# Cross-attention on one core: interleaved query columns, a shorter key ring, and two moves in the order of work

**Profiler page.** The page is one execution under the profiler, slowest core; times in us unless marked ns, Lnnn a source line. Parts: engine busy times, 40 slices in busy tenths (PEclk is TensorE's granted clock), DMA queues, the critical chain, the costliest instruction groups (busy, mean ns, idle before and its releaser), DMA issues.

```text
span 2632.5 us, 37371 instructions
## 1 busy us (share of the span) xinstructions
PE 2526.2 (96%) x13125; PEld 1843.3 (70%) x13125; DVE 1621.9 (62%) x2964; ACT 1716.9 (65%) x3830; POOL 408.0 (15%) x564
## 2 busy tenths in 40 slices
PE   8999999999999947999999999999999999999997
PEld 8999999999999933455655556556555555556554
DVE  3131111111111138899898898898998998899881
ACT  3131222121211127999999999999999999999992
POOL 0000000000000012122122132132132221222210
PEclk9999999999999968999999999999999999999998
DMA  9473333232323246566666667566576666666641
GB/s 231 126 237 128 116 113 125 102 127 101 126 98 125 77 108 133 107 137 139 130 140 140 126 142 143 121 147 142 115 153 140 118 149 142 120 144 146 121 100 54
DMA packets 287618, 341.25 MB, mean 130 GB/s; under 512 B 89406, under 2 KB 181694, under 8 KB 287430
## 3 DMA queue, kind: packets, MB, share of 16 engines
q1 hardware_dynamic: 234032, 275.93, 46.7%
q10 hardware_dynamic: 53398, 62.93, 7.4%
HBM read 186.71 MB, written 83.89 MB: 103 GB/s over the span
## 4 chain that ended last, share of the span: by engine, by line
PE 54%; ACT 4%; DVE 4%; issue 2%; DMA 1%; SPq 0%; DVEq 0%
PE st_ps L808 11%; PE m_ps L843 11%; PE s_ps L794 11%; PE m_ps L866 11%; PE o_ps L822 10%; ACT probs L913 2%; ACT s_ps L921 2%; DVE negmax L977 1%; DVE neglse L1010 1%; DVE neglse L1005 0%; DVE neglse L1008 0%; DVE small L984 0%; DMA small<-in_group_rows 0%; DMA qpack<-q_out 0%; DVE kpack L963 0%
## 5 line engine op out<-in xcount | busy, mean ns | idle before, releaser
L921 ACT ACTIVATE s_ps<-s_ps,negmax 128x427 f32<-128x427 f32 x1280 | 764.5, 604 | 74.1 <-DVE small L984 74.0
L977 DVE TENSOR_REDUCE negmax<-s_ps 128x2 f32<-128x854 f32 x640 | 665.3, 1039 | 126.7 <-PE s_ps L794 124.9
L913 ACT ACTIVATE probs<-st_ps 128x1024 f32<-128x1024 f32 x640 | 662.2, 1035 | 74.4 <-PE st_ps L808 66.4
L794 PE MATMUL s_ps<-kpack,qpack 96*128 96x512 f32 x1280 | 426.2, 415 | 39.1 <-ACT s_ps L921 32.8
L464 PE MATMUL v_ps<-w_split,ctx_split 128*128 128x320 f32 (+2 forms) x3072 | 453.7, 309 | 1.4 <-DVE w_split L386 1.4
L464 PEld LDWEIGHTS v_ps<-w_split,ctx_split 128*128 128x128 f32 (+2 forms) x3072 | 451.4, 186 | 2.4 <-DVE w_split L386 1.7
L447 PE MATMUL k_ps<-ctx_split,w_split 128*128 128x428 f32 (+2 forms) x2280 | 428.0, 349 | 4.5 <-DVE ctx_split L386 4.5
L808 PE MATMUL st_ps<-qpack,kpack 104*128 104x512 f32 x1280 | 419.1, 409 | 13.7 <-ACT probs L913 12.0
L447 PEld LDWEIGHTS k_ps<-ctx_split,w_split 128*128 128x128 f32 x2280 | 410.2, 189 | 19.8 <-DVE ctx_split L386 4.8
L794 PEld LDWEIGHTS s_ps<-kpack,qpack 96*128 96x128 f32 x1280 | 230.1, 191 | 227.1 <-issue 115.6
L391 DVE TENSOR_TENSOR k_out<-k_ps,k_out 128x427 fp32r<-128x427 f32 (+2 forms) x97 | 56.1, 578 | 530.8 <-ACT k_out L287 530.8
(11 more groups left out here) (54 smaller groups left out, 1460.5 us busy)
## 6 DMA issues: line engine op xcount, KB each, us to landing
kpack<-kT SPq DMA_DIRECT2D x240, 256.0 KB, 5.4
qpack<-q_out SPq DMA_DIRECT2D x240, 256.0 KB, 5.7
kT<-k_out ACTq DMA_DIRECT2D x160, 217.5 KB, 2.2
ctx_split_raw<-in_ctxT SPq DMA_DIRECT2D x128, 214.0 KB, 4.4
xs_raw<-in_xT SPq DMA_DIRECT2D x80, 256.0 KB, 5.8
out<-in_xT SPq DMA_DIRECT2D x80, 256.0 KB, 6.2
out_yT<-out SPq DMA_DIRECT2D x80, 256.0 KB, 3.4
v_ip_rows<-v_out ACTq DMA_DIRECT2D x48, 320.0 KB
```

The lines of the kernel that those rows point to most:

```text
L794: last = nc.tensor.matmul(s_ps[:, n % 2, z, :], qpack[0:ROWS_S, r, j, t * P:(t + 1) * P], kpack[0:ROWS_S, r, j, :], start=True, stop=True)
L913: nc.scalar.activation(probs[:, at:at + 2, :], st_ps[:, :, :], ACT.Exp).then_inc(p_done, 1)
L921: last = nc.scalar.activation(s_ps[:, n % 2, z, SMALL:TOK], s_ps[:, n % 2, z, SMALL:TOK], ACT.Exp, bias=negmax[:, r, IP, j, t:t + 1], accu ...
L977: nc.vector.tensor_reduce(negmax[:, r, IP, j, t0:t0 + 2], s_ps[:, n % 2, :, SMALL:TOK], AX_X, ALU.max, negate=True).then_inc(s_max, 1)
```

**Starting point.**

- time, median of 3 runs: 2634.56 us (2626.64 to 2636.62)
- profiled execution, own time: 2634.56 us
- its span in the profile: 2632.5 us
- TensorE matmuls busy: 2526.2 us, 96%
- ScalarE busy: 1716.9 us, 65%
- VectorE busy: 1621.9 us, 62%
- GpSimd busy: 408.0 us, 15%
- mean granted TensorE clock: 0.982
- from 1000 to 2500 us: TensorE, ScalarE, VectorE busy: 1468.06, 1413.15, 1348.04 us

**Reference program.**

```python
x: (16, 512, 640)   context: (16, 512, 1024)   20 heads of 32
q = heads(x @ to_q)
for g in (txt: 77, obj: 4, oth: 4, ip: 427):
    k, v = heads(context[:, g] @ to_k_g), heads(context[:, g] @ to_v_g)
    h_g  = softmax(q @ k.T / sqrt(32)) @ v
out = (h_txt + h_obj + h_oth + h_ip) @ to_out_w + to_out_b + x
```

**Modification.** Five things are changed.

- The ring of key buffers in the first stage has three places in place of five.
- The eight pieces of the value weights for the text group are split from the first key block of run 1 on, in place of the second; the order in which they are loaded stays.
- In the scores by token, the 128 query columns of tile t are the tokens 4i + t, in place of 128t + i; the stationary operand is read with a step of four elements (16 bytes). `queries_of` is new and gives that view.
- Accordingly VectorE's transposition writes its 32 columns of each tile with a step of four elements, and the DMA that copies the log sums writes and reads 128 contiguous elements per row, in place of four pieces of 32.
- In VectorE's slot, `heads_hi` of step 7 stands behind `pair_max`, next to `heads_lo`, in place of ahead of it.

```diff
-KR = 5
+KR = 3
...
-        spread("w", "v_txt", ("k", 1, 1), (2, 2, 2, 2))
+        spread("w", "v_txt", ("k", 1, 0), (2, 2, 2, 2))
...
+        def queries_of(r, j, t):
+
+            return qpack[0:ROWS_S, r, j, :].rearrange("c (i t) -> c t i", t=QT)[:, t, :]
+
...
                 for b in range(QT):
-                    rows = qpack[ROWS_S:ROWS_ST, u % QKR, :, :].bitcast(F32).rearrange("c j (t b i) -> c j t b i", t=QT, b=QT)
-                    sp.dma_start(rows[:, :, :, b, :], lse_t[b * TURN:(b + 1) * TURN, :].bitcast(F32)
-                                 .rearrange("c (t i) -> c t i", t=QT)).then_inc(lse_packed[u % QKR], 16)
+                    sp.dma_start(qpack[ROWS_S:ROWS_ST, u % QKR, :, b * P:(b + 1) * P].bitcast(F32),
+                                 lse_t[b * TURN:(b + 1) * TURN, :].bitcast(F32)).then_inc(lse_packed[u % QKR], 16)
...
-                    last = nc.tensor.matmul(s_ps[:, n % 2, z, :], qpack[0:ROWS_S, r, j, t * P:(t + 1) * P],
+                    last = nc.tensor.matmul(s_ps[:, n % 2, z, :], queries_of(r, j, t),
                                             kpack[0:ROWS_S, r, j, :], start=True, stop=True)
...
-                nc.vector.transpose(lse_t[:, :].bitcast(F32).rearrange("c (t i) -> c t i", t=QT), neglse2[:, :, :, :, :].bitcast(F32).rearrange("p t a g j -> p t (a g j)")).then_inc(lse_turned, 1)
+                nc.vector.transpose(lse_t[:, :].bitcast(F32).rearrange("c (i t) -> c t i", t=QT), neglse2[:, :, :, :, :].bitcast(F32).rearrange("p t a g j -> p t (a g j)")).then_inc(lse_turned, 1)
...
                 for k in range(STEPS):
-                    if k == 7 and unit(m - 4):
-                        heads_hi(m - 4)
                     u, p = pair_at(m, k)
                     if unit(u):
                         pair_max(u, p)
...
                     if k == 7 and unit(m - 4):
+                        heads_hi(m - 4)
                         heads_lo(m - 4)
```

**Outcome.** The edit cost 0.92% of the run time.

The changed kernel takes 2655.55 us (median; 2652.94 to 2659.32) where the kernel before takes 2631.77 us on the same chip: a ratio of 1.0092, 95% interval 1.0066 to 1.0117. The profiled execution has 2657.83 us and a span of 2655.9 us.

The account below looks back on a forecast made before the run. The prediction took TensorE as the limit where the change acts most often, the second stage. It added 24 us for the move to 2634.6 us, the rest at about nothing: 2658.6, rounded down to 2658 us, between 2636 and 2680.

Parts of the forecast that it names:

- The predicted time, 2658 us: Whole kernel: 2634.6 + 24 = 2658.6 us, rounded down; chances 0.07 faster, 0.18 within 0.5%, 0.75 slower.
- +24 us for the move: Second stage, VectorE's high half of the heads behind the maximum: 0.30 us later output products, over 80 groups.
- That the move delays the output products: Second stage, every head group: low half of the queries ends later on VectorE, so TensorE's output products start 0.30 us later.
- The 96% by which the forecast called TensorE the limit: Second stage, 80 head groups at 19.6 us each: TensorE 96% busy, stopping only where another engine's result is late.
- Its size, 0.30 us a unit and 24 us: Second stage: 0.72 us added behind the maximum, less idle 0.42 us, leaves 0.30 us; over 80 groups +24 us.
- That the strided weight load stays at 191 ns: Scores' strided weight load on TensorE: reads the same bytes, so 191 ns expected unchanged, priced at about nothing.
- That a load twice as long, past what a matmul covers, would cost 240 us: Worse tail, scores' weight load: past the 0.21 us a matmul covers, about 0.19 us x 1280 = 240 us; no chance given.
- That fewer, larger packets gain nothing: Packing of the log sums: over 9 us before it is used, so fewer pieces gain nothing.
- That ring and split cost 0 to 5 us: Context stage: earlier split may remove 1.42 us idle, three buffers may add store waits of a few microseconds; +0 to 5 us.

**Why the total was right and its parts were not.**

The main cause of the 0.92% is not one but three costs that add up. By a run of each alone: the moved cast of the heads costs 0.40% (10 us), the strided weight load of the scores 0.34% (9 us), the shorter ring with the earlier split 0.20% (5 us). Their product is 1.0094, the changed kernel's ratio 1.0092 (1.0066 to 1.0117).

- **The predicted time, 2658 us, hit; the sum behind it did not.** It was made of +24 us for the move and nothing else. The right total came from one term more than twice too large, another that was taken as zero, and a third whose range was left out of the sum. That they made up for each other was luck.
- **That the move delays the output products: right.** The reasoning was that the high half of the heads filled a gap of VectorE before, would stand on its path after, and would push back the low half of the queries, for which the output products wait. With the move alone TensorE idles 0.23 us in front of those products, by name for the low half of the queries and not for ScalarE (69 times between 1000 and 2500 us; no such wait is recorded before), and VectorE's share of the chain of waits goes from 4% to 15%. The 96% by which the forecast called TensorE the limit of this stage is its share of the whole span; from 1000 to 2500 us it is 1468.06 of 1500 us, 98%.
- **Its size, 0.30 us a unit and 24 us: mis-sized, 0.19 us and 10 us measured.** The forecast took the 0.72 us of the added cast and subtracted the idle 0.42 us ahead of the next maximum. The 0.72 us is right, from the cast's start to the start of the low half that depends on it (1799.13 to 1799.85 with the move alone). The slack was larger than the recorded idle time: a maximum starts 0.60 us after the low half of the heads starts, though that runs 0.69 us (1799.85 to 1800.45), so before it could have started at 1813.68 + 0.60 = 1814.28 and stood 0.51 us ahead of its real start, 1814.79. From start to start the stretch from one maximum to the next is 1.21 + 0.72 + 0.60 = 2.53 us with the move alone; before it was 2.30 us (1812.49 to 1814.79). That is 0.23 us more. The first of the two maxima starts 0.65 us after its scores start in place of 0.69 us, now that no cast stands ahead of it, and 0.19 us is left, as in the unit time. The other part is the count. Not 80 units pay 0.19 us: those that were steady before, three of five, are 42 of 80 and give 8 us of the 10 us. Three of the first units, which have no output products, lose 0.1 us each (about 18.99 to 19.09 us), and the unit after each change of batch loses nothing (19.87 to 19.79 us). The unit at the change of batch goes from 20.72 to 21.02 us on average, but without the move it already scatters from 20.56 to 20.87 us between profiles.
- **That the strided weight load stays at 191 ns: wrong.** It takes 309 ns (189 contiguous, medians). With the rest of the interleave kept and only the read made contiguous again (which pairs the columns with other tokens' log sums and so gives other results), the load went back to 189 ns and the kernel took 2627.48 us against 2627.77 us, ratio 0.9999. The Trainium skill ("SBUF — State Buffer", section "Door 1: The DMA port swizzle") says that consecutive accesses within one 16-byte line run at full bandwidth and each crossing to a new line pays; with a step of 16 bytes every element is in a new line, and the two runs agree in direction. By the same rule the transposition's strided write should be slower too, and it is: 409 ns against 311 ns. The same passage gives 4 fp32 elements as how far a stride is free; read as a step of four, that is not what was measured here, 309 ns against 189 ns.
- **That a load twice as long, past what a matmul covers, would cost 240 us: wrong as a mechanism.** By its own terms the sum would be 0.38 - 0.21 = 0.17 us x 1280, 218 us, and with the load as measured, 0.309 us, and 0.23 us from one matmul to the next in the trace still about 100 us. The recorded loads grew by 120 ns x 1280 = 154 us and the kernel by 9 us. In the middle of a stream of matmuls the longer load costs nothing that shows: from the start of a pair of scores to the next start it is 0.47 us with either read. Only behind the values, where TensorE's weight side had stood idle for 0.84 us, is the second load exposed: 0.86 us for the pair in place of 0.72. That is two of the eight pairs of scores in a unit. One of the two is covered by a wait that was there: from the values to the output products it is 2.39 us with either read. At the other, 0.13 us x 80 = 10 us is left.
- **That fewer, larger packets gain nothing: right.** 30,720 packets fewer and a slower transposition together gave a ratio of 0.9999; neither was measured by itself.
- **That ring and split cost 0 to 5 us: right, at the upper end of the range**, but the term was then left out of the sum. It is 0.20% (0.10% to 0.30%), 5 us. TensorE's idle time ahead of the value products went, as expected, and 1.9 to 6.5 us of TensorE waiting came, behind ScalarE's wait for the stores of the three buffers.

**What to carry to other kernels.**

Count a queue of instructions by the distance between their starts, as the trace shows it for the same pair of neighbours, not by duration plus a fixed issue time; over 80 repetitions 0.1 us is 8 us, a third of the loss. Idle time recorded ahead of an instruction can be less than the slack it has: here 0.42 us for 0.51 us. A weight load that gets longer was paid here only where TensorE's weight side had been idle, not by its record times its count. And a total that comes out right proves no term of it: one run with each part alone, and one with the suspected part undone, were enough here to see that the parts add up.

**What the runs showed of the hardware.**

A weight load of 96x128 fp32r elements with a step of 16 bytes is recorded at 309 ns (contiguous: 189 ns), longer than the 0.23 us from one matmul to the next (1.61 us for seven), and is still hidden in a stream, where these loads come in pairs between contiguous ones; a longer run of strided loads was not measured. A transposition of 128x128 elements takes 409 ns with a strided write and 311 ns without. On VectorE a maximum starts 0.60 us after a cast or subtraction of 0.68 to 0.69 us on which it does not depend; the subtraction that depends on the cast starts 0.72 us after it. With three buffers, the wait for stores in the first 65 us idled TensorE for 1.86, 3.52, 4.28 and 6.49 us in four profiles of the same code in that stage.
